# A local-attention stack with a second attention beside it, on 8 cores: the softmax maximum subtracted by a matmul in PSUM, and the rotary product written half-exchanged

## Chip, cores and metric

One Trainium2 chip, all 8 cores, one launch. The time is device microseconds of the slowest core, median of the runs. Engines: PE is TensorE, DVE is VectorE, ACT is ScalarE, POOL is GpSimd, SP issues the DMAs.

## Reference, cut to what matters

```python
x = hidden                      # (2, 2048, 128)
xn = layernorm(x)
out = x + nystrom_attention(xn) + local_stack(xn)

def local_stack(x):             # DEPTH = 6, 16 heads of 64, window 32
    for i in range(6):
        x = attn_layer(shift_tokens(x), Wqkv[i], ...) + x
        x = ffn_layer(shift_tokens(x), ...) + x
    return x

def attn_layer(x, Wqkv, qs, ksc, Wo):
    q, k, v = split(x @ Wqkv)                        # 16 heads of 64
    q = l2norm(q) * qs; k = l2norm(k) * ksc
    q = q * cos * scale + rotate_half(q) * sin * scale
    k = k * cos / scale + rotate_half(k) * sin / scale
    # each window of 32 queries sees its own and the previous window's keys
    sim = where(mask, -max, einsum('bhwie,bhwje->bhwij', q, k2) * 8)
    return softmax(sim) @ v2 @ Wo
# rotate_half(x) = concat(-x2, x1)
```

## The kernel before

Each core has a slab of 640 tokens (5 tiles of 128) with a halo tile before it and recomputes what the windows reach back to, so the cores do not talk. First comes the Nystrom attention's setup with its pseudo-inverse; then the main loop, which the change touches, over 31 tiles (6 in the first layer, 5 in each of the other five). A tile is split in two **units** of 8 heads (half 0 and half 1): 62 units.

The main loop is a software pipeline written out by hand. Step `s` calls, on every engine, the stages in a fixed order, each for its own unit: `at(k)` is unit `s - k`, so a unit goes through stages 0 to 8 in nine steps. The engines meet only through semaphores: `after(eng, sem, n)` waits until `sem` has been raised n + 1 times. Stages 6, 7 and 8 (the feed-forward net, FFN) run once a tile: at(6) and at(8) in **odd** steps, at(7) in **even** ones. So two steps, a pair, are the period of the pattern.

What a unit goes through, with the profile's lines:
- at(0): PE projects q, k and v, three fp32r matmuls of 512 columns each (L1230 to L1232, high and low parts), v only after q has been read (`q_used`). ACT squares q and k (L948, L960). DVE multiplies q and k from PSUM with the cosine table into `rc` and the sine table into `rs` (L1129, four products of 512 elements a step), sums the squares (L1169, L1173) and makes the inverse norms `r` (L1197, L1204, L1213). POOL adds the exchanged halves of `rs` to `rc` (L908, four additions of 256 elements a step).
- at(1): POOL multiplies by `r` (L885). PE transposes q (L1307) and k (L1359); ACT copies them to `qb` (L972) and `kb` (L1008).
- at(2): PE puts the mask (L1249, bf16) and the scores (L1253) into the PSUM bank `bS`. DVE takes the maximum of each head (L1086) and subtracts it from the scores into `e` in SBUF (L1102). ACT takes the exponential in place (L964). DVE sums and inverts (L1178, L1181), POOL multiplies (L921).
- at(3) to at(5): PE transposes `e` (L1300), ACT copies (L987); PE multiplies by v (L1334), ACT copies `oT` (L993); PE projects (L1370).
- at(6): DVE adds to the stream (L1080), PE transposes (L1287), DVE makes the statistics (L1137, L1157, L1163) and, at the end of the step, `xn` (L1221). at(7): PE transposes `xn` (L1291), ACT copies it (L979), PE multiplies by W1 (L1239). at(8): ACT's Gelu with a table load before and after (L934, L938), DVE L1094, PE L1317, DVE L1062.

ACT's order in a step, shortened: Gelu, q square, halo, k square, exponential, copy of q (L972), xnT, pT (L987), oT, kb, logarithms, xs, vtok, and in 30 of the units a cast of the next layer's weights (L1051). PE's: scores, q and k projections, L1287 or L1291, L1300, L1307, L1317, L1334, v projection, L1359, L1370, L1239. DVE's: L1080, maximum, L1094, subtraction, L1137, q rotation, L1062, L1157, k rotation, L1163, sum of squares, L1173, L1178, L1181, L1197 and the small ones, L1221. POOL's: L885, weight parts (L896) or tables (L206), rotation, xs_lo (L915), L921.

There is one bank `bS`, so the scores of a unit wait until the previous unit's have been read:

```python
after(pe, sub_done, u.g - 1)
nc.tensor.matmul(bS[:, :], identb[:, :], mask[...], start=True, stop=True)
```

Of the kernel before, what the change touches and what calls it, by code (L numbers as in the profile page):

```python
# [9 lines left out]
P = 128  # L10
BATCH, SEQ, D = 2, 2048, 128
DEPTH, HEADS, DH = 6, 16, 64
INNER = HEADS * DH
WIN = 32
WINS = P // WIN
HALF = DH // 2
# [121 lines left out]
def program(nc, hid, slab, a_wqkv, a_bqkv, a_wout, a_bout, wqkv, q_scale, k_scale, wo, ln_g, ln_b, w1, b1, w2, b2,  # L138
# [6 lines left out]
    with ctx:  # L145
# [599 lines left out]
        with ExitStack() as scope:  # L745
# [5 lines left out]
            ss0, ss = buf("ss0", [P, 2 * UH]), buf("ss", [P, 2, 2 * UH])  # L751
            lns, r0 = buf("lns", [P, 2 * UH]), buf("r0", [P, 2, 2 * UH])
            r1, r = buf("r1", [P, 2 * UH]), buf("r", [P, 2, 2 * UH])
            rc, rs = (buf(n, [P, 2, 2, UH, DH]) for n in ("rc", "rs"))
            qkn = buf("qkn", [P, 2, UH, DH])
            qb = buf("qb", [P, UP, WINS, 2, WIN])
            kb = buf("kb", [P, 2, UP, WIN + P])
            vtok = buf("vtok", [P, 2, 2, 2, 4, DH])
            v2 = buf("v2", [P, 2, WINS, 2, 4, DH])
            sm = buf("sm", [P, 2, UH])  # L760
            e = buf("e", [P, 2, UH, 2 * WIN])
            den, rden = buf("den", [P, UH]), buf("rden", [P, 2, UH])
            pT = buf("pT", [P, 2, 4, 4, 2, WIN])
# [25 lines left out]
            q_used, k_used, rot_ready = sem("q_used"), sem("k_used"), sem("rot_ready")  # L789
            qn_ready, kn_ready, qT_mm, kT_mm = sem("qn_ready"), sem("kn_ready"), sem("qT_mm"), sem("kT_mm")  # L790
            qb_ready, halo_ready, kb_ready = sem("qb_ready"), sem("halo_ready"), sem("kb_ready")
            s_mm, max_done, sub_done, e_ready = (sem(n) for n in ("s_mm", "max_done", "sub_done", "e_ready"))
            den_done, rden_ready, p_ready = sem("den_done"), sem("rden_ready"), sem("p_ready")
            pT_mm, pT_ready, av_mm, oT_ready = (sem(n) for n in ("pT_mm", "pT_ready", "av_mm", "oT_ready"))
            y_mm, y_used = sem("y_mm"), sem("y_used")
# [30 lines left out]
            with nc.Block() as block:  # L826
# [40 lines left out]
                def _(pool):  # L867
# [4 lines left out]
                    def step(at, own):  # L872
# [6 lines left out]
                        if u:  # L879

                            after(pool, r_ready, u.g)
                            after(pool, rot_ready, u.g)
                            after(pool, kT_mm, u.g - 1)
                            for k, done in enumerate((qn_ready, kn_ready)):
                                nc.gpsimd.tensor_tensor(qkn[:, k, :, :], rc[:, u.half, k, :, :],  # L885
                                                        r[:, u.half, k * UH:(k + 1) * UH].unsqueeze(2).broadcast_to([P, UH, DH]),
                                                        ALU.mult).then_inc(done, 1)
                        u = at(0)
# [13 lines left out]
                        if u:  # L902

                            for k, used in enumerate((q_used, k_used)):
                                after(pool, used, u.g)
                                for hf in range(2):
                                    dst = rc[:, u.half, k, :, hf * HALF:(hf + 1) * HALF]
                                    last = nc.gpsimd.tensor_tensor(dst, dst, rs[:, u.half, k, :, (1 - hf) * HALF:(2 - hf) * HALF], ALU.add)  # L908
                            last.then_inc(rot_ready, 1)
                        u = at(-1)  # L910
                        if u and u.half == 0:
# [15 lines left out]
                def _(act):  # L927
                    def step(at, own):
# [31 lines left out]
                            nc.scalar.activation(sq[:, UW:2 * UW], bA[1][:, :], ACT.Square).then_inc(k_sq, 1)  # L960
                        u = at(2)
                        if u:
                            after(act, sub_done, u.g)
                            nc.scalar.activation(e[:, u.half, :, :], e[:, u.half, :, :], ACT.Exp).then_inc(e_ready, 1)  # L964
                        u = at(1)
                        if u:

# [87 lines left out]
                def _(dve):  # L1055
# [9 lines left out]


                    nc.vector.memset(qb[:, :, :, :, :], 0.0)
                    nc.vector.memset(pT[:, :, :, :, :, :], 0.0).then_inc(zeros, 1)
                    nc.vector.tensor_tensor(par_halo[:, :], par[:, 0, B_B2:B_B2 + 1], earlier, ALU.mult).then_inc(f2_halo, 1)

                    def step(at, own):
# [10 lines left out]
                        u = at(2)  # L1082
                        if u:
                            after(dve, s_mm, u.g)
                            after(dve, sub_done, u.g - 2)
                            nc.vector.tensor_reduce(sm[:, u.half, :], s_view, AX.X, ALU.max).then_inc(max_done, 1)  # L1086
                        u = at(8)
                        if u and u.half == 1:
                            after(dve, f2_gelu, u.n)
# [5 lines left out]
                                    out=hb[0:n, k, :], in0=bO[0:n, k * P:(k + 1) * P], scalar=par[0:n, u.layer, B_VAL + k:B_VAL + k + 1],  # L1095
                                    in1=ge[0:n, k, :], op0=ALU.add, op1=ALU.mult)
                            last.then_inc(f2_h, 1)
                        u = at(2)
                        if u:
                            after(dve, max_done, u.g)  # L1100
                            after(dve, pT_mm, u.g - 2)
                            nc.vector.tensor_tensor(e[:, u.half, :, :], s_view, sm[:, u.half, :].unsqueeze(2).broadcast_to([P, UH, 2 * WIN]),  # L1102
                                                    ALU.subtract).then_inc(sub_done, 1)
                        t = own(2)
                        if t is not None:
                            after(dve, d_y, t)
# [13 lines left out]

                        def rotate(u, k, source, ready, done):

                            by_head = source.rearrange("p (h d) -> p h d", d=DH)
                            dve.wait_ge(f_tab, 4 * (u.layer + 1))

                            after(dve, ready, u.g)
                            after(dve, kn_ready, u.g - 2)
                            for out, i in ((rc, 2 * k), (rs, 2 * k + 1)):
                                last = nc.vector.tensor_tensor(out[:, u.half, k, :, :], by_head,  # L1129
                                                               tab[:, u.layer % 2, i, u.t:u.t + 1, :].broadcast_to([P, UH, DH]), ALU.mult)  # L1130
                            last.then_inc(done, 1)


# [92 lines left out]
                def _(pe):  # L1226
# [15 lines left out]
                    def step(at, own):  # L1242
                        u = at(2)
                        if u:

                            after(pe, qb_ready, u.g)
                            after(pe, kb_ready, u.g)
                            after(pe, sub_done, u.g - 1)
                            nc.tensor.matmul(bS[:, :], identb[:, :], mask[:, 0 if u.t == HALO_TILES else 1, :], start=True, stop=True)  # L1249
                            for c in range(UP):  # L1250
                                for w in range(WINS):
                                    i = ((c // 2 * 2 + w // 2) * 2 + c % 2) * 2 * WIN
                                    last = nc.tensor.matmul(  # L1253
                                        bS[rows(w % 2), i:i + 2 * WIN], qb[:, c, w, :, :].rearrange("p a q -> p (a q)"),
                                        kb[:, u.half, c, w * WIN:w * WIN + 2 * WIN], start=False, stop=True, skip_group_check=True)
                            last.then_inc(s_mm, 1)
# [22 lines left out]
                        if u:  # L1279
                            after(pe, k_used, u.g - 1)  # L1280
                            project(u, bA[1][:, :], INNER, k_mm)
                        u = at(6)
                        if u and u.half == 1:

# [54 lines left out]
                        if t is not None:  # L1339

                            after(pe, kb_ready, N_UNITS - 1)
                            after(pe, sub_done, N_UNITS - 1)
                            after(pe, d_oT, t - 1)
                            after(pe, d_add, t - 1)
                            after(pe, d_n, t)
                            for c in range(PAIRS):
                                last = nc.tensor.transpose(psum[:, 2 * 512 + c * P:2 * 512 + (c + 1) * P],
                                                           p1[:, t % 2, 2 * c:2 * c + 2, :].rearrange("p h m -> p (h m)"), ident)
                            last.then_inc(d_tr, 1)
# [106 lines left out]
```

## Time and profile before

| | |
|---|---|
| runs (us) | 820.55, 821.23, 847.22; median 821.23 |
| profiled execution, slowest core | span 819.2 us (cores 813.1 to 819.2) |
| profiled execution's own total | not listed apart; the median is 2.0 us over its span |
| busy share | PE 89%, DVE 82%, ACT 73%, POOL 58% |
| PE clock, mean granted | 0.981 to 0.990 of full speed |

The span runs from the first to the last instruction of a core. A busy PE is modelled, and not PE at its peak. The main loop fills about the last three quarters of the span, and its steps repeat, so one pair of steps read closely stands for most of it.

### The profile page before, as it was taken

The numbers are of one execution on the slowest core, as the hardware profiler recorded it, in microseconds if no ns is written. First come the engines' busy times: TensorE is split into PE (matmuls) and PEld (weight loads), VectorE is DVE, ScalarE is ACT, GpSimd is POOL, SyncE is SP. The second block draws the span as 40 slices with busy tenths as digits, with TensorE's granted clock in tenths as the row PEclk, the third lists the DMA queues.
The fourth block names the chain that finished last, engine by engine and source line by source line (L and its number), as shares of the span: only waits on it lengthen the run. The fifth ranks groups of instructions, "written<-read, shape, count | busy, mean of one in ns | idle before, by whom it ended". The sixth has DMA issues, their size and how long they took to land. (4 is left out here: it accounts for less than half of the span.)

```text
span 819.2 us, 21592 instructions; the slowest of 8 cores (813.1 to 819.2 us)
## 1 busy us (share of the span) xinstructions
PE 725.0 (89%) x7678; PEld 587.3 (72%) x7678; DVE 674.6 (82%) x1474; ACT 597.5 (73%) x1248; POOL 476.2 (58%) x578
## 2 busy tenths in 40 slices
PE   1789999997899998999999999999999999999994
PEld 0467769985677777777777777777777777777774
DVE  5644445558999999999999999999999999999873
ACT  1623332324888889988999889888999888888754
POOL 0500007007997677777777877777777776666310
PEclk9979999996999999999999999999999999999999
DMA  7400001002422233423232333423333322222100
GB/s 174 79 0 1 1 1 53 1 1 54 115 66 74 60 88 90 120 60 103 67 105 66 78 78 80 110 62 92 92 90 104 78 53 54 78 54 67 48 1 16
DMA packets 41466, 53.53 MB, mean 65 GB/s; under 512 B 12948, under 2 KB 19090, under 8 KB 41362
## 3 DMA queue, kind: packets, MB, share of 16 engines
q1 hardware_dynamic: 41362, 52.17, 25.0%
q8 instruction: 62, 1.02, 0.5%
q14 instruction: 42, 0.34, 0.1%
HBM read 19.31 MB, written 0.33 MB: 24 GB/s over the span
## 5 line engine op out<-in xcount | busy, mean ns | idle before, releaser
L908 POOL TENSOR_TENSOR rc<-rc,rs 128x256 f32<-128x256 f32 x248 | 174.4, 731 | 66.1 <-DVE rs L1129 66.1
L885 POOL TENSOR_TENSOR qkn<-rc,r 128x512 f32<-128x512 f32 x124 | 126.9, 1045 | 32.8 <-DVE r L1213 32.8
L1230 PE MATMUL psum<-wqkv_hi,xs_hi 128*128 128x512 f32 x186 | 88.1, 473 | 15.8 <-DVE rs L1129 11.8
L1129 DVE TENSOR_TENSOR rc<-psum,tab 128x512 f32<-128x512 f32 x124 | 84.8, 684 | 5.9 <-issue 3.3
L921 POOL TENSOR_TENSOR e<-e,rden 128x512 f32<-128x512 f32 x62 | 64.8, 1045 | 42.2 <-DVE rden L1181 42.1
L1129 DVE TENSOR_TENSOR rs<-psum,tab 128x512 f32<-128x512 f32 x124 | 84.2, 679 | 0.0
L1253 PEld LDWEIGHTS psum<-kb,qb 128*64 128x64 f32 x1984 | 62.9, 138 | 16.9 <-issue 16.9
L1232 PE MATMUL psum<-wqkv_hi,xs_lo 128*128 128x512 f32 x186 | 74.9, 403 | 0.0
L1231 PE MATMUL psum<-wqkv_lo,xs_hi 128*128 128x512 f32 x186 | 74.9, 403 | 0.0
L1169 DVE TENSOR_REDUCE ss<-sq 128x16 f32<-128x1024 f32 x62 | 74.8, 1207 | 0.0
L987 ACT COPY pT<-psum 64x512 f32<-64x512 f32 x124 | 71.6, 578 | 1.5
L972 ACT COPY qb<-psum 64x512 f32<-64x512 f32 x124 | 71.3, 575 | 1.1 <-PE psum L1307 0.4
L1253 PE MATMUL psum<-kb,qb 128*64 128x64 f32 x1984 | 71.4, 225 | 0.0
L1334 PE MATMUL psum<-pT,v 128*64 128x64 f32 x1984 | 71.4, 225 | 0.0
L1334 PEld LDWEIGHTS psum<-pT,v 128*64 128x64 f32 x1984 | 62.9, 138 | 9.0 <-issue 5.5
L1370 PE MATMUL psum<-oT,wo_sb 128*128 128x128 f32 x496 | 65.7, 275 | 1.2 <-DVE xa L1062 1.2
L1197 DVE TENSOR_TENSOR r<-r 128x16 f32<-128x16 f32 x62 | 53.0, 854 | 12.6 <-ACT r L1041 11.2
L948 ACT ACTIVATE sq<-psum 128x512 f32<-128x512 f32 x62 | 37.1, 598 | 34.3 <-PE psum L1232 34.0
L1370 PEld LDWEIGHTS psum<-oT,wo_sb 128*128 128x128 f32 x496 | 60.2, 192 | 1.8 <-issue 1.8
L1230 PEld LDWEIGHTS psum<-wqkv_hi,xs_hi 128*128 128x128 f32 x186 | 35.4, 190 | 32.6 <-DVE rs L1129 20.6
L964 ACT ACTIVATE e<-e 128x512 f32<-128x512 f32 x62 | 39.1, 630 | 26.7 <-DVE e L1102 26.7
L703 POOL MEMSET yp<- 128x1152 f32 x1 | 1.1, 1057 | 84.9 <-POOLq L493 84.9
(190 smaller groups left out, 1813.5 us busy)
## 6 DMA issues: line engine op xcount, KB each, us to landing
v<-vtok SPq DMA_DIRECT2D x186, 128.0 KB, 2.4
stage<-in_L_ffn_Wqkv SPq DMA_DIRECT2D x36, 256.0 KB, 3.0
v<-vtok SPq DMA_DIRECT2D x124, 64.0 KB, 2.1
wo_sb<-in_L_ffn_Wo SPq DMA_DIRECT2D x6, 512.0 KB, 4.3
w_sb<-in_L_ffn_W SPq DMA_DIRECT2D x6, 341.0 KB, 3.6
xtok<-in_hidden SPq DMA_DIRECT2D x2, 512.0 KB, 5.2
consts<-in_constants SPq DMA_DIRECT2D x1, 849.0 KB, 11.1
w_sb<-in_L_ffn_W SPq DMA_DIRECT2D x6, 128.0 KB
```

What stands on the lines that cost most here:

```text
L885: nc.gpsimd.tensor_tensor(qkn[:, k, :, :], rc[:, u.half, k, :, :], r[:, u.half, k * UH:(k + 1) * UH].unsqueeze(2).broadcast_to([P, UH, DH] ...
L908: last = nc.gpsimd.tensor_tensor(dst, dst, rs[:, u.half, k, :, (1 - hf) * HALF:(2 - hf) * HALF], ALU.add)
L972: last = nc.scalar.copy(qb[rows(hp), :, :, hp, :], bT[rows(hp), :].rearrange("p (c w q) -> p c w q", c=UP, w=WINS))
L987: last = nc.scalar.copy(pT[rows(x), u.half, :, :, x, :], bX[rows(x), :].rearrange("p (i j q) -> p i j q", i=4, j=4))
L1129: last = nc.vector.tensor_tensor(out[:, u.half, k, :, :], by_head, tab[:, u.layer % 2, i, u.t:u.t + 1, :].broadcast_to([P, UH, DH]), ALU.mult)
L1169: nc.vector.tensor_reduce(ss0[:, :], sq[:, :].rearrange("p (h d) -> p h d", d=DH), AX.X, ALU.add)\
L1230: nc.tensor.matmul(out_bank, xs_hi[:, u.slot, :], wqkv_hi[:, lb, c], start=True, stop=False)
L1231: nc.tensor.matmul(out_bank, xs_hi[:, u.slot, :], wqkv_lo[:, lb, c], start=False, stop=False)
L1232: nc.tensor.matmul(out_bank, xs_lo[:, u.slot, :], wqkv_hi[:, lb, c], start=False, stop=True).then_inc(done, 1)
L1253: last = nc.tensor.matmul(bS[rows(w % 2), i:i + 2 * WIN], qb[:, c, w, :, :].rearrange("p a q -> p (a q)"), kb[:, u.half, c, w * WIN:w * WI ...
L1334: last = nc.tensor.matmul(by_pair[rows(h), a, :, w, :], v2[:, u.slot, w, u.half, a * 2 + h, :], pT[:, u.half, a * 2 + w // 2, w % 2 * 2 + ...
L1370: last = nc.tensor.matmul(bY[:, 0:P], wo_sb[:, u.half * 4 + c, :], oT[:, u.slot, u.half, c, :], start=(u.half == 0 and c == 0), stop=(u.ha ...
```

## The change

Two edits, both in the main loop.

The subtraction leaves DVE. The maximum is written negated, as fp32r (`negate=True`), and a matmul with an fp32r identity adds it, spread over the 64 columns of each head, onto the scores in `bS`. ACT's exponential reads `bS` and writes `e`. The bank is free when the exponential is done (`e_ready`) and not when the subtraction is. The matmul stands in PE's order behind the k projection.

The sine product writes its halves exchanged (`::-1`), so that POOL adds whole rows: two additions of 512 elements a step.

```diff
-            rc, rs = (buf(n, [P, 2, 2, UH, DH]) for n in ("rc", "rs"))
+            rc, rs = (buf(n, [P, 2, 2, UH, 2, HALF]) for n in ("rc", "rs"))
-            sm = buf("sm", [P, 2, UH])
+            sm = buf("sm", [P, 2, UH], part)
+            identr = buf("identr", [P, P], part)
# POOL
-                                for hf in range(2):
-                                    dst = rc[:, u.half, k, :, hf * HALF:(hf + 1) * HALF]
-                                    last = nc.gpsimd.tensor_tensor(dst, dst, rs[:, u.half, k, :, (1 - hf) * HALF:(2 - hf) * HALF], ALU.add)
+                                whole = rc[:, u.half, k, :, :, :].rearrange("p h f d -> p (h f d)")
+                                last = nc.gpsimd.tensor_tensor(whole, whole, rs[:, u.half, k, :, :, :].rearrange("p h f d -> p (h f d)"), ALU.add)
# ACT, at(2)
-                            after(act, sub_done, u.g)
-                            nc.scalar.activation(e[:, u.half, :, :], e[:, u.half, :, :], ACT.Exp).then_inc(e_ready, 1)
+                            after(act, shifted, u.g)
+                            after(act, pT_mm, u.g - 2)
+                            nc.scalar.activation(e[:, u.half, :, :], bS[:, :].rearrange("p (h c) -> p h c", c=2 * WIN), ACT.Exp)\
+                                .then_inc(e_ready, 1)
# DVE
+                    nc.vector.tensor_copy(identr[:, :], ident).then_inc(zeros, 1)
...
-                            after(dve, sub_done, u.g - 2)
-                            nc.vector.tensor_reduce(sm[:, u.half, :], s_view, AX.X, ALU.max).then_inc(max_done, 1)
+                            after(dve, shifted, u.g - 2)
+                            nc.vector.tensor_reduce(sm[:, u.half, :], s_view, AX.X, ALU.max, negate=True).then_inc(max_done, 1)
...
-                        u = at(2)
-                        if u:
-                            after(dve, max_done, u.g)
-                            after(dve, pT_mm, u.g - 2)
-                            nc.vector.tensor_tensor(e[:, u.half, :, :], s_view, sm[:, u.half, :].unsqueeze(2).broadcast_to([P, UH, 2 * WIN]),
-                                                    ALU.subtract).then_inc(sub_done, 1)
...
-                            for out, i in ((rc, 2 * k), (rs, 2 * k + 1)):
-                                last = nc.vector.tensor_tensor(out[:, u.half, k, :, :], by_head,
-                                                               tab[:, u.layer % 2, i, u.t:u.t + 1, :].broadcast_to([P, UH, DH]), ALU.mult)
+                            for out, i in ((rc[:, u.half, k, :, :, :], 2 * k), (rs[:, u.half, k, :, ::-1, :], 2 * k + 1)):
+                                last = nc.vector.tensor_tensor(out, by_head,
+                                                               tab[:, u.layer % 2, i, u.t:u.t + 1, :].rearrange("p t (f d) -> p t f d", f=2)
+                                                               .broadcast_to([P, UH, 2, HALF]), ALU.mult)
# PE
-                            after(pe, sub_done, u.g - 1)
+                            after(pe, e_ready, u.g - 1)
...
+                        u = at(2)
+                        if u:
+                            pe.wait_ge(zeros, 1)
+                            after(pe, max_done, u.g)
+                            nc.tensor.matmul(bS[:, :], identr[:, :], sm[:, u.half, :].unsqueeze(2).broadcast_to([P, UH, 2 * WIN]),
+                                             start=False, stop=True, skip_group_check=True).then_inc(shifted, 1)
```

## Rows read from the trace of the kernel before

**Rows 1.** Windows view, 500 to 600 us: busy us of each engine, clock, DMA.

```profile
core 0: us, PE busy (x) PEld busy (x) DVE busy (x) ACT busy (x) POOL busy (x), PEclk, DMA share, GB/s
500.00:600.00 100.00, 92.53 (x1102) 75.02 (x1102) 94.73 (x213) 90.28 (x192) 77.03 (x93) 1.00 0.32 83
```

**Rows 2.** Waits view, whole span: total us, times, longest.

```profile
ACT e L964 <- DVE e L1102: 26.7, 31, 3.0
```

**Rows 3.** Timeline, a pair of steps without weight casts: start, length, engine, line.

```profile
562.35 0.68 DVE L1129 TENSOR_TENSOR rc<-psum,tab 128x512 f32<-128x512 f32 x1
563.79 1.42 POOL L908 TENSOR_TENSOR rc<-rc,rs 128x256 f32<-128x256 f32 x2
565.70 0.14 DVE L1163 TENSOR_SCALAR ve<-mv 128x1 f32<-128x1 f32 x1
565.86 1.41 POOL L908 TENSOR_TENSOR rc<-rc,rs 128x256 f32<-128x256 f32 x2 [0.66 <-DVE rs L1129]
566.99 0.38 PE L1249 MATMUL psum<-mask,identb 128*128 128x512 bf16 x1 [0.73 <-issue]
567.01 0.30 DVE L1173 TENSOR_SCALAR ss<-ss 128x16 f32<-128x16 f32 x1
568.30 0.99 DVE L1197 TENSOR_TENSOR r<-r 128x16 f32<-128x16 f32 x1 [0.17 <-ACT r L1041]
569.53 0.17 DVE L1213 SCALAR_TENSOR_TENSOR r<-r 128x16 f32<-128x16 f32 x1
569.64 0.40 PE L1232 MATMUL psum<-wqkv_hi,xs_lo 128*128 128x512 f32 x1
570.14 0.68 DVE L1086 TENSOR_REDUCE sm<-psum 128x8 f32<-128x512 f32 x1
570.28 0.33 PE L1291 MATMUL psum<-consts,xn 128*128 128x128 f32 x1 [0.24 <-DVE xn L1221]
570.85 0.69 DVE L1102 TENSOR_TENSOR e<-psum,sm 128x512 f32<-128x512 f32 x1
570.88 0.66 PE L1307 MATMUL psum<-consts,qkn 128*128 128x128 f32 x4
571.58 0.63 ACT L964 ACTIVATE e<-e 128x512 f32<-128x512 f32 x1 [0.83 <-DVE e L1102]
572.12 1.16 ACT L972 COPY qb<-psum 64x512 f32<-64x512 f32 x2
580.27 0.60 ACT L948 ACTIVATE sq<-psum 128x512 f32<-128x512 f32 x1
580.96 0.69 DVE L1129 TENSOR_TENSOR rc<-psum,tab 128x512 f32<-128x512 f32 x1
```

**Rows 4.** Timeline, the same places in a pair with weight casts.

```profile
505.50 0.69 DVE L1129 TENSOR_TENSOR rc<-psum,tab 128x512 f32<-128x512 f32 x1 [0.28 <-issue]
513.30 0.68 DVE L1086 TENSOR_REDUCE sm<-psum 128x8 f32<-128x512 f32 x1
515.28 1.16 ACT L972 COPY qb<-psum 64x512 f32<-64x512 f32 x2
524.63 0.69 DVE L1129 TENSOR_TENSOR rc<-psum,tab 128x512 f32<-128x512 f32 x1 [0.27 <-issue]
```

**Rows 5.** Timeline, PE: a projection that comes out of a wait.

```profile
572.79 0.50 PE L1230 MATMUL psum<-wqkv_hi,xs_hi 128*128 128x512 f32 x1 [0.17 <-DVE rs L1129]
573.13 0.40 PE L1231 MATMUL psum<-wqkv_lo,xs_hi 128*128 128x512 f32 x1
573.37 0.39 PE L1232 MATMUL psum<-wqkv_hi,xs_lo 128*128 128x512 f32 x1
```

**Rows 6.** Lines view: line, engine, operation, count, busy us, mean ns, idle before.

```profile
L908 POOL TENSOR_TENSOR rc<-rc,rs 128x256 f32<-128x256 f32 x248 | 174.4, 731 | 66.1 <-DVE rs L1129 66.1
L1129 DVE TENSOR_TENSOR rs<-psum,tab 128x512 f32<-128x512 f32 x124 | 84.2, 679 | 0.0
L896 POOL TENSOR_TENSOR wqkv_lo<-stage,wqkv_hi 128x512 fp32r<-128x512 f32 x30 | 38.3, 1277 | 0.0
```

More of the change, by code:

```diff
@@ L791, in program @@
             qb_ready, halo_ready, kb_ready = sem("qb_ready"), sem("halo_ready"), sem("kb_ready")
-            s_mm, max_done, sub_done, e_ready = (sem(n) for n in ("s_mm", "max_done", "sub_done", "e_ready"))
+            s_mm, max_done, shifted, e_ready = (sem(n) for n in ("s_mm", "max_done", "shifted", "e_ready"))
             den_done, rden_ready, p_ready = sem("den_done"), sem("rden_ready"), sem("p_ready")
@@ L884, in step @@
                             for k, done in enumerate((qn_ready, kn_ready)):
-                                nc.gpsimd.tensor_tensor(qkn[:, k, :, :], rc[:, u.half, k, :, :],
+                                nc.gpsimd.tensor_tensor(qkn[:, k, :, :], rc[:, u.half, k, :, :, :].rearrange("p h f d -> p h (f d)"),
                                                         r[:, u.half, k * UH:(k + 1) * UH].unsqueeze(2).broadcast_to([P, UH, DH]),
@@ L1067, in _ @@
                     nc.vector.memset(qb[:, :, :, :, :], 0.0)
-                    nc.vector.memset(pT[:, :, :, :, :, :], 0.0).then_inc(zeros, 1)
+                    nc.vector.memset(pT[:, :, :, :, :, :], 0.0)
+                    nc.vector.tensor_copy(identr[:, :], ident).then_inc(zeros, 1)
                     nc.vector.tensor_tensor(par_halo[:, :], par[:, 0, B_B2:B_B2 + 1], earlier, ALU.mult).then_inc(f2_halo, 1)
@@ L1121, in rotate @@
                         def rotate(u, k, source, ready, done):
-                            by_head = source.rearrange("p (h d) -> p h d", d=DH)
+                            by_head = source.rearrange("p (h f d) -> p h f d", f=2, d=HALF)
                             dve.wait_ge(f_tab, 4 * (u.layer + 1))
@@ L1341, in step @@
                             after(pe, kb_ready, N_UNITS - 1)
-                            after(pe, sub_done, N_UNITS - 1)
+                            after(pe, e_ready, N_UNITS - 1)
                             after(pe, d_oT, t - 1)
```

## The prediction

> **What bounds the kernel now.** The page's engine line gives no engine a wide lead over the whole span. The windows view over 100 us of the main loop [rows 1] is closer: DVE 94.7, PE 92.5, ACT 90.3, POOL 77.0 us busy. Three engines lie within 5 us of each other, so busy time does not say who sets the pace, and an engine made lighter may only go idle. The waits view [rows 2] has the first hint: ACT stands 26.7 us in all before the exponential for DVE's subtraction, 31 times, so once in two steps.
>
> So I followed a pair of steps in the timeline [rows 3]. Its period is the distance between two q rotations of odd steps, 562.35 to 580.96 = 18.61 us. Walking back from the second: it starts 0.69 after ACT's square at 580.27, which is the end of an unbroken row of ACT work from the exponential at 571.58 on. That exponential waits for DVE's subtraction (570.85), which waits for the maximum (570.14), and DVE has no idle time from 562.35 to there but 0.17 before L1197, which the lock below hides. This is a ring in three arcs:
> - DVE, q rotation of the odd step to maximum of the even step: 570.14 - 562.35 = 7.79
> - maximum, subtraction, exponential, start of the copy of qT (L972): 572.12 - 570.14 = 1.98
> - ACT, from L972 on through two table loads to the square, and DVE's next rotation: 580.96 - 572.12 = 8.84
>
> Sum 18.61. In pairs with weight casts the same places read [rows 4] 7.80, 1.98 and 9.35, sum 19.13: only ACT's arc is longer. Everything outside the ring costs nothing until it becomes late.
>
> **Taking the subtraction out of the odd step** (DVE L1102, 0.69 long [rows 3], about 0.6 from its start to the next one's) is not worth its time: the q rotation behind it starts at 580.96, 0.69 after the square it needs has started, and that square takes 0.60; with the subtraction gone it could start only about 0.05 sooner. In the cast pair it already sat 0.28 idle [rows 4]. I count 0. DVE will show some 0.6 us of new idle time there.
>
> **In the even step** the subtraction is on the ring, and a matmul takes its place. This is the main term. PE's order puts the shift behind the k projection and ahead of three things: the transpose of xn (L1291), the transposes of e (L1300) and of q (L1307). Now PE has its last projection matmul at 569.64 and goes on at 570.28, long before the maximum is over (570.14 + 0.68 = 570.82). With the change it must stand until then, and all three come behind. The copy of qT (L972), next in ACT's order after the exponential, needs L1307. From the start of the maximum:
> - maximum 0.69, semaphore to PE 0.05 (L1291 starts 0.06 after xn's end)
> - shift to next matmul: 0.34, as a projection matmul of the same 512 columns and type has when it comes out of a wait [rows 5]; 0.23 as in the stream
> - L1291 to L1307 0.60 [rows 3], of which I take 0.55, since L1291 is then no longer the one that comes out of a wait
> - L1307 to its end 0.60 to 0.66, semaphore to ACT 0.05
>
> The middle is 2.30 against 1.98: +0.32 a pair (from 2.18 to 2.38, so +0.20 to +0.40). The exponential itself is early: with the shift's own 0.50 [rows 5] and 0.04 to ACT it could begin 0.69 + 0.05 + 0.50 + 0.04 = 1.28 after the maximum's start, where it now begins 1.44 after. The 0.16 gains nothing, since ACT then waits for qT. Read from PSUM I take it to cost what it did (0.63; the square reads PSUM in 0.60 [rows 3]); it is hidden in that wait either way.
>
> **The rotation on POOL.** L908 has 4 additions of 256 elements a step, 731 ns each; they become 2 of 512. The weight subtraction L896 is the same kind of work, two full inputs of 512, at 1277 [rows 6]. So 2.55 against 2.92 us a step. POOL has 23% idle, so this counts only where DVE waits for it. It does so at two places. L1173 (16 elements) at 567.01 ends with L908's end, 567.27, not after its own 0.17. The second addition starts at 565.86 whatever its size; with 1.28 it ends at 567.14, and L1173's followers (L1178, reciprocal, POOL's L921, and L1197, which ends with L921) all come 0.10 to 0.13 sooner. That is on the ring: -0.10. In the even step the four additions follow each other and L1173 would gain up to the whole 0.37; but the ring is in ACT there, so 0.
>
> L1173 and L1197 are held by a running POOL instruction: L1197 takes 0.99 where L1213, as small, takes 0.17 just behind it, when POOL is silent [rows 3]. The Trainium skill, page SBUF — State Buffer, section Who interferes with whom, says that VectorE and GpSimd share a port pair which whoever comes first keeps for its whole instruction. By that rule fewer but longer additions can also hurt: see the rival below. The rows above agree with the rule.
>
> **The rotation on DVE.** Four products a step keep their 512 elements; the sine one writes its halves in reversed order, and all have runs of 32. No row has DVE writing backwards. Nearest are the cosine and sine products themselves, 0.68 us [rows 3, 6], which read the same sources. I take 0. The upper bound is an estimate: +0.10 for each of the four that are on the ring, a little over the 0.08 by which 0.68 exceeds the 0.60 between their starts, so up to +0.4 a pair. Below 0 nothing speaks, since the element count stays.
>
> **PE's own load** rises by 0.23 to 0.34 a step, 0.6 a pair, plus the stand of about 0.9 in the even step. Before the even step's scores it has 0.73 idle (566.99, waiting for ACT's kb); carried through the order of PE I find about 0.5 us left there. So PE does not become the bound, but it is near. The scores now wait for e_ready instead of sub_done; between the two lie the v projection, the transposes of k and the output projection in PE's order, so the exponential is long over. Behind that wait stand the projections, which have the same margin. The identity's extra copy on DVE happens once, 0.2 us, beside the fill.
>
> **The sum.** +0.32 - 0.10 = +0.22 a pair. Of the 31 pairs (62 units) the 4 that fill the 8-step pipeline do not have the ring (without the FFN's stages; there I let the subtraction's 0.6 and PE's new wait cancel), so 27: +5.9 us. At the end the other attention's tiles lie between; there PE and ACT set the pace, I count 0. The profiled execution spans 819.2 us and has no total of its own here; the median of the runs is 2.0 over that. So 819.2 + 5.9 + 2.0 = 827.
>
> **Rivals.**
> 1. *Only the exponential matters.* If the transposes of q are not late for ACT (PE reaches them sooner than I think), the middle falls to 1.28 + 0.54 = 1.82, -0.16, and with POOL -0.26 a pair: 821.2 - 7.0 = 814. For it: L1307 now ends at 571.54, 0.58 before L972. Against: the sum of starts above.
> 2. *DVE was the bound.* Then all its 0.60 to 0.72 a step comes off, 1.3 a pair, and 0.1 at POOL: 821.2 - 38 = 783. For it: 95% busy. Against: the ACT row without a gap, and the 0.28 that DVE waited before the q rotation.
> 3. *Slower: the longer hold of POOL.* If an addition starts so that a small DVE operation of the odd step (L1163 at 565.70, between the two additions; or L1173) meets its beginning, DVE is held up to 1.28 instead of 0.73: +0.55 a pair, 15 us, and with the forecast's +5.9 this is 842. It decides once the first addition starts later than 565.70 - 1.28 = 564.42; it starts at 563.79, so 0.6 us is missing. The rule of the page named above gives the same price.
> 4. *It does not do all it says*: reversed writes cost 0.10 each, or POOL gains nothing from the merge. Then +0.32 to +0.7 a pair: 830 to 840.
>
> **How the numbers follow.** Forecast 827 (0.56), rival 1 at 814 (0.17), rival 2 at 783 (0.09), rival 3 at 842 (0.07), rival 4 at 830 to 840 (0.11). The unknown sizes of the forecast (0.20 to 0.40 less 0.10, times 27) give 824 to 829. The range takes in rivals 1 and most of 4: 810 to 838, leaving 0.17 out. Two per cent, about what a measurement can tell from no change, is 16.4 us: faster is rival 2 and a tail of rival 1, 0.11; slower is rival 3 and the edge of rival 4, 0.09; the rest 0.80.
>
> **What would show it.** In the new profile: PE idle about 0.8 us before the shift in even steps, and L972 there waiting for L1307; DVE well under 90 in the 100 us window, ACT no busier; a pair at 18.8 and 19.35 us; L908 at 1277 ns; both products of L1129 at 680. A wrong ring shows as a pair under 18.4 with DVE still above 90, and costly reversed writes as a sine product over 750 ns.

## The result, and the profile after

The change made the kernel slower by 1.2%: 831.06 us, the median of its runs, against 821.08 for the kernel before on the same chip; ratio 1.012, with a 95% interval of 1.0105 to 1.0135. The profiled execution spans 829.2 us against 819.2. The prediction had 827 in a range of 810 to 838, and "within 2%" as the likeliest case.

First the windows view of the kernel after, over the same 100 us as [rows 1] (length, then busy us of PE, PE's weight loads, DVE, ACT and POOL, the granted clock as a share of full speed, the DMA share and GB/s):

```profile
500.00:600.00 100.00, 88.40 (x1089) 75.70 (x1100) 84.67 (x196) 87.85 (x188) 74.06 (x73) 1.00 0.33 87
```

The change did to VectorE what it set out to do: 84.7 us busy where it had 94.7 [rows 1]. The fall of TensorE from 92.5 to 88.4 must not be read the same way. This core's trace holds none of the 62 mask matmuls (L1247, 376 ns each where they are recorded); the weight loads in front of them are all there. Core 5 has the records in both traces, and the windows view of its 26 whole pairs of the main loop reads, before and after:

```profile
252.27:743.52 491.25, 453.02 (x5410) 368.15 (x5409) 466.10 (x1043) 438.34 (x935) 366.45 (x449) 1.00 0.31 80
256.52:754.49 497.97, 452.12 (x5463) 376.87 (x5462) 416.70 (x990) 439.17 (x935) 351.77 (x344) 1.00 0.30 79
```

TensorE is busy as long as before, although it has the 52 shift matmuls in addition, and ScalarE is too; VectorE has lost a tenth of its work and GpSimd a little; and the same pairs take 6.7 us longer. Had one only the busy shares, this would look like a relief; it is a delay.

Next the timeline of a pair of steps without weight casts, core 0 (start, length, engine, line, operation, tiles, and in brackets the idle time before it and what ended that). It answers to [rows 3]. In the kernel after, L1126 is the rotation, L1171 the small operation that was L1173, L1195 was L1197, L1089 the maximum, L1284 the new shift, L1295, L1304 and L1311 the transposes of xn, e and q, L965 the exponential and L974 the copy of qT.

```profile
683.71 0.69 DVE L1126 TENSOR_TENSOR rc<-psum,tab 128x512 f32<-128x512 f32 x1 [0.75 <-ACT sq L948]
687.24 1.27 POOL L908 TENSOR_TENSOR rc<-rc,rs 128x512 f32<-128x512 f32 x1 [0.87 <-DVE rs L1126]
688.38 0.17 DVE L1171 TENSOR_SCALAR ss<-ss 128x16 f32<-128x16 f32 x1
689.46 1.04 POOL L921 TENSOR_TENSOR e<-e,rden 128x512 f32<-128x512 f32 x1 [0.17 <-DVE rden L1179]
689.63 0.90 DVE L1195 TENSOR_TENSOR r<-r 128x16 f32<-128x16 f32 x1 [0.25 <-ACT r L1043]
690.99 0.40 PE L1230 MATMUL psum<-wqkv_hi,xs_lo 128*128 128x512 f32 x1
691.38 0.68 DVE L1089 TENSOR_REDUCE sm<-psum 128x8 fp32r<-128x512 f32 x1
692.21 0.45 PE L1284 MATMUL psum<-sm,identr 128*128 128x512 f32 x1 [0.83 <-DVE sm L1089]
692.50 0.27 PE L1295 MATMUL psum<-consts,xn 128*128 128x128 f32 x1
692.61 0.60 PE L1304 MATMUL psum<-consts,e 128*128 128x128 f32 x4
692.70 0.60 ACT L965 ACTIVATE e<-psum 128x512 f32<-128x512 f32 x1 [0.61 <-PE psum L1284]
693.05 0.60 PE L1311 MATMUL psum<-consts,qkn 128*128 128x128 f32 x4
693.73 1.18 ACT L974 COPY qb<-psum 64x512 f32<-64x512 f32 x2 [0.43 <-PE psum L1311]
701.01 0.38 PE L1284 MATMUL psum<-sm,identr 128*128 128x512 f32 x1
702.59 0.69 DVE L1126 TENSOR_TENSOR rc<-psum,tab 128x512 f32<-128x512 f32 x1 [0.75 <-ACT sq L948]
```

The period is 702.59 - 683.71 = 18.88 us, against 18.61 before [rows 3]. The same three arcs can be read off:

- DVE, q rotation of the odd step to the maximum of the even step: 691.38 - 683.71 = 7.67 (before 7.79)
- from the maximum to the copy of qT: 693.73 - 691.38 = 2.35 (before 1.98)
- ACT, from there to the square, and the next q rotation: 702.59 - 693.73 = 8.86 (before 8.84)

The middle shows where the 0.37 sits. PE stands 0.83 before the shift, waiting for the maximum; the transposes queue behind it; ACT's exponential runs early (1.32 after the maximum's start, where it was 1.44 [rows 3]), and then ACT stands 0.43 for the transposes of q, which it did not do before. In the odd step the shift (701.01) comes without a wait, and DVE, relieved there of its subtraction, simply waits 0.75 for ACT's square before it rotates q.

The waits view says the same of the whole span (waiting operation, what ended the wait: total us, times, longest):

```profile
PE psum L1284 <- DVE sm L1089: 24.4, 30, 1.3
ACT qb L974 <- PE psum L1311: 13.0, 31, 0.4
DVE rc L1126 <- ACT sq L948: 17.8, 21, 2.5
```

30 and 31 times: once in two steps. And the lines view (count, then busy us, mean ns, idle before), for the operations of [rows 6]:

```profile
L908 POOL TENSOR_TENSOR rc<-rc,rs 128x512 f32<-128x512 f32 x124 | 157.4, 1281 | 80.1 <-DVE rs L1126 80.1
L1126 DVE TENSOR_TENSOR rs<-psum,tab 128x512 f32<-128x512 f32 x124 | 84.4, 681 | 0.0
```

GpSimd's additions are half as many and 1281 ns each (2 x 731 before), and the sine product that writes its halves in exchanged order costs 681 ns, where it cost 679 in order [rows 6].

**Where the 10.0 us of span went**, on the slowest core of each, by the starts of operations in the two timelines. L915 is GpSimd's first subtraction in the main loop; the ring's first pair is the one that begins with the q rotation of step 9, the first step with all stages:

| stretch | before | after | difference |
|---|---|---|---|
| start to the first L915 (code that the change leaves alone) | 184.75 | 183.33 | -1.4 |
| from there to the first q rotation | 2.95 | 5.06 | +2.1 |
| from there to the first maximum | 12.32 | 11.88 | -0.4 |
| from there to the ring's first pair (the pipeline fills) | 58.80 | 60.88 | +2.1 |
| from there to the last odd q rotation, 26 pairs | 491.12 | 498.06 | +6.9 |
| from there to the end | 69.26 | 69.99 | +0.7 |

The 26 pairs grow by 0.267 us each: 18.60 became 18.87 without casts, 19.11 became 19.38 with them (medians). So 7 of the 10 us are the ring, and 3 are at its two sides. The first stretch differs by some 6 us between the cores of one execution (178.4 to 184.8 before, 178.9 to 183.3 after), so its -1.4 says nothing about the change. The others hold on all eight cores: from L915 to the first q rotation 2.95 to 2.96 before and 5.05 to 5.06 after, the fill 58.7 to 59.8 and 60.1 to 61.2, the end 69.3 to 69.6 and 69.9 to 70.2.

### The profile page after: what moved, and what is told of

Read it like the earlier page. It is cut to its first block and busy times, and to the rows that moved or that the text cites. A ratio compares the mean times of both kernels' runs of the same rounds, so it can differ in the third digit from the quotient of the medians.

```text
span 829.2 us, 21531 instructions; the slowest of 8 cores (824.3 to 829.2 us)
## 1 busy us (share of the span) xinstructions
PE 710.7 (86%) x7678; PEld 597.8 (72%) x7740; DVE 619.2 (75%) x1413; ACT 599.1 (72%) x1248; POOL 461.8 (56%) x454
## 5 line engine op out<-in xcount | busy, mean ns | idle before, releaser
L908 POOL TENSOR_TENSOR rc<-rc,rs 128x512 f32<-128x512 f32 x124 | 157.4, 1281 | 80.1 <-DVE rs L1126 80.1
L1126 DVE TENSOR_TENSOR rc<-psum,tab 128x512 f32<-128x512 f32 x124 | 85.1, 686 | 29.5 <-ACT sq L948 17.8
L1228 PE MATMUL psum<-wqkv_hi,xs_hi 128*128 128x512 f32 x186 | 88.4, 475 | 10.8 <-DVE rs L1126 5.2
L921 POOL TENSOR_TENSOR e<-e,rden 128x512 f32<-128x512 f32 x62 | 64.8, 1045 | 41.2 <-DVE rden L1179 41.2
L1126 DVE TENSOR_TENSOR rs<-psum,tab 128x512 f32<-128x512 f32 x124 | 84.4, 681 | 0.0
L974 ACT COPY qb<-psum 64x512 f32<-64x512 f32 x124 | 71.9, 580 | 13.8 <-PE psum L1311 13.0
L1195 DVE TENSOR_TENSOR r<-r 128x16 f32<-128x16 f32 x62 | 34.5, 556 | 41.4 <-ACT r L1043 41.3
L1228 PEld LDWEIGHTS psum<-wqkv_hi,xs_hi 128*128 128x128 f32 x186 | 35.7, 192 | 24.8 <-DVE rs L1126 8.2
L965 ACT ACTIVATE e<-psum 128x512 f32<-128x512 f32 x62 | 37.1, 598 | 20.8 <-PE psum L1284 20.7
L724 DVE TENSOR_TENSOR ti<-idc,psum 128x256 f32<-128x256 f32 x72 | 30.4, 422 | 23.4 <-PE psum L662 22.3
```

What stands on the lines that cost most here:

```text
L908: last = nc.gpsimd.tensor_tensor(whole, whole, rs[:, u.half, k, :, :, :].rearrange("p h f d -> p (h f d)"), ALU.add)
L974: last = nc.scalar.copy(qb[rows(hp), :, :, hp, :], bT[rows(hp), :].rearrange("p (c w q) -> p c w q", c=UP, w=WINS))
L1126: last = nc.vector.tensor_tensor(out, by_head, tab[:, u.layer % 2, i, u.t:u.t + 1, :].rearrange("p t (f d) -> p t f d", f=2) .broadcast_to ...
L1228: nc.tensor.matmul(out_bank, xs_hi[:, u.slot, :], wqkv_hi[:, lb, c], start=True, stop=False)
```

## Experiments

Nine kernels, each timed against the kernel before. The arcs are medians in us over the pairs without casts, in the order DVE, middle, ACT; the pair is given without and with casts.

**The shift alone**, with the old rotation: the change without this part of it.

```diff
-for out, i in ((rc[:, u.half, k, :, :, :], 2 * k), (rs[:, u.half, k, :, ::-1, :], 2 * k + 1)):
+for out, i in ((rc, 2 * k), (rs, 2 * k + 1)):
...
-    last = nc.gpsimd.tensor_tensor(whole, whole, rs[:, u.half, k, :, :, :]..., ALU.add)
+    for hf in range(2):
+        dst = rc[:, u.half, k, :, hf * HALF:(hf + 1) * HALF]
+        last = nc.gpsimd.tensor_tensor(dst, dst, rs[:, u.half, k, :, (1 - hf) * HALF:(2 - hf) * HALF], ALU.add)
```

> The shift matmul alone, with the rotation of the kernel before (four additions of 256 on POOL, no reversed write). Ring theory: the middle arc (maximum of the even step to the copy of qT) stays at the changed kernel's 2.34, the DVE arc goes back from 7.68 to 7.79, so a pair without casts is 18.98 and the kernel is about 3 us slower than the changed one: 834. Rival (the merge of POOL's additions bought nothing): 831, the same as the changed kernel.

Measured: 833.88 us against 821.36, ratio 1.0159 (1.0138 to 1.0179). Arcs 7.79, 2.34, 8.85; pair 18.99 and 19.49. The first arc is that of the kernel before, the second that of the kernel after. One row of its timeline shows why the first is back:

```profile
691.25 0.29 DVE L1171 TENSOR_SCALAR ss<-ss 128x16 f32<-128x16 f32 x1
```

It is drawn out to 0.29 again, as L1173 was with 0.30 [rows 3], where the kernel after has 0.17: GpSimd's two short additions end later than its one long one.

**The rotation alone**: the kernel before, with the exchanged sine product and the merged additions; the subtraction stays on DVE.

```diff
-for out, i in ((rc, 2 * k), (rs, 2 * k + 1)):
+for out, i in ((rc[:, u.half, k, :, :, :], 2 * k), (rs[:, u.half, k, :, ::-1, :], 2 * k + 1)):
...
-    for hf in range(2):
-        last = nc.gpsimd.tensor_tensor(dst, dst, rs[...], ALU.add)
+    last = nc.gpsimd.tensor_tensor(whole, whole, rs[:, u.half, k, :, :, :]..., ALU.add)
```

> The exchanged sine product and POOL's two additions alone, DVE still subtracts. Ring theory: DVE arc 7.68 instead of 7.79, middle 1.98 as before, a pair without casts 18.49; over 26 pairs -2.9 us: 818. Rival (a reversed write or the longer additions cost something): 821 or more.

Measured: 818.99 against 821.36, ratio 0.9979 (0.9969 to 0.999). Arcs 7.68, 1.98, 8.84; pair 18.50 and 19.00. Its additions take 1281 ns and its sine product 681, as in the kernel after.

So the rotation is a small gain by itself, -2.4 us. The first arc alone gives 26 x 0.11 = 2.9; the fill takes about 1 back, as it is 59.8 to 60.5 on the eight cores here. The two parts add up: +12.5 for the shift and -2.4 for the rotation make +10.1, and the change measured +10.0.

**The shift in one kind of unit only.** The maximum that the ring passes through belongs to a unit of the even step (half 0). Two kernels, both with the new rotation, let one half take the matmul and the other the old subtraction on DVE:

```diff
 u = at(2)
-if u:
+if u and u.half == 1:      # the other kernel: u.half == 0
     after(pe, max_done, u.g)
     nc.tensor.matmul(bS[:, :], identr[:, :], sm[:, u.half, :]..., start=False, stop=True)
...
+if u and u.half != 1:      # the other kernel: u.half != 0
+    nc.vector.tensor_tensor(e[:, u.half, :, :], s_view, sm2[:, :]..., ALU.subtract).then_inc(sub_done, 1)
...                         # the maximum, the exponential and the wait for bS follow each half's way
```

The one with the shift in half 1 alone:

> Merged rotation; the units of half 1, whose scores come in odd steps, are shifted by the matmul, those of half 0 are still subtracted by DVE. Ring theory: the odd step's subtraction was not on the ring and neither is its matmul, so the pair is that of the rotation alone, 18.49, and the time 818 to 819. Rival theory (every matmul added to PE costs the same wherever it stands; the changed kernel's loss without the rotation's gain is 13 us for 62): half of it, 818 + 6.5 = 824.5, pair 18.7.

Measured: 820.43, ratio 0.9992 (0.9982 to 1.0003). Arcs 7.68, 1.98, 8.83; pair 18.48 and 18.99. Its timeline at the q rotations at both ends of a pair and the maximum and copy of qT between them (L980 is that copy here):

```profile
674.58 0.69 DVE L1142 TENSOR_TENSOR rc<-psum,tab 128x512 f32<-128x512 f32 x1 [0.85 <-issue]
682.26 0.68 DVE L1099 TENSOR_REDUCE sm<-psum 128x8 f32<-128x512 f32 x1
684.24 1.16 ACT L980 COPY qb<-psum 64x512 f32<-64x512 f32 x2
693.06 0.69 DVE L1142 TENSOR_TENSOR rc<-psum,tab 128x512 f32<-128x512 f32 x1 [0.85 <-issue]
```

0.85 us idle in front of each q rotation, where the kernel with the rotation alone has 0.19 to 0.30: the 0.6 that the odd step's subtraction took have become idle time of DVE, and the pair is the one of the rotation alone, within 0.02. That subtraction was worth nothing on the ring. The run is still 1.4 us longer than the rotation alone and misses the expected 818 to 819. Its 26 pairs give none of that, they are 0.9 shorter together (487.5 against 488.4); the loop's start does, with the 2.1 us between L915 and the first q rotation that the kernel after has too.

The one with the shift in half 0 alone:

> Merged rotation; only the units of half 0, whose scores come in even steps, are shifted by the matmul. Ring theory: all the loss is here, pair 18.87 and 19.38 as in the changed kernel, 829 to 831. Rival theory (each matmul costs the same): 824.5, pair 18.7.

Measured: 831.0, ratio 1.0129 (1.0103 to 1.0154). Arcs 7.68, 2.34, 8.85; pair 18.87 and 19.38. The same places:

```profile
702.23 0.69 DVE L1142 TENSOR_TENSOR rc<-psum,tab 128x512 f32<-128x512 f32 x1 [0.30 <-issue]
709.90 0.68 DVE L1096 TENSOR_REDUCE sm<-psum 128x8 fp32r<-128x512 f32 x1
710.73 0.46 PE L1303 MATMUL psum<-sm,identr 128*128 128x512 f32 x1 [0.79 <-DVE sm L1096]
712.25 1.17 ACT L980 COPY qb<-psum 64x512 f32<-64x512 f32 x2 [0.43 <-PE psum L1330]
```

This is the whole loss of the change, with half of its edit. 26 x 0.37 = 9.6 of the 12.0 us between it and the rotation alone are the middle arc.

**The shift behind the transposes of e.** If the loss is the place in PE's order and not the matmul, moving it helps, and the middle should come to the 1.82 that the prediction's first rival asked for.

```diff
-u = at(2)                  # was ahead of the transposes of xn, e and q
-if u:
-    after(pe, max_done, u.g)
-    nc.tensor.matmul(bS[:, :], identr[:, :], sm[:, u.half, :]...).then_inc(shifted, 1)
...
 last.then_inc(pT_mm, 1)    # the transposes of e
+u = at(2)
+if u:
+    after(pe, max_done, u.g)
+    nc.tensor.matmul(bS[:, :], identr[:, :], sm[:, u.half, :]...).then_inc(shifted, 1)
```

> The changed kernel with one move: in PE's order the shift matmul stands behind the transposes of e and not ahead of L1291. Ring theory: PE fills the wait for the maximum with xn's and e's transposes, so the copy of qT starts 1.86 after the maximum (0.83 to the shift, 0.49 to the exponential, 0.54 to the copy) instead of 2.34; pair 7.68 + 1.86 + 8.85 = 18.39, and with the slower start of the changed kernel 817 to 819. Rival (the loss is PE's added work, or the exponential reading PSUM): no change from 831.

Measured: 815.3, ratio 0.9922 (0.9908 to 0.9936), better than the 817 to 819 expected, which had reckoned with the slow fill of the kernel after. Arcs 7.68, 1.81, 8.83; pair 18.32 and 18.83. From its timeline (core 1; here L1289 is xn, L1298 e, L1304 the shift, L1311 q):

```profile
695.40 0.68 DVE L1089 TENSOR_REDUCE sm<-psum 128x8 fp32r<-128x512 f32 x1
695.54 0.33 PE L1289 MATMUL psum<-consts,xn 128*128 128x128 f32 x1 [0.15 <-DVE xn L1219]
695.71 0.60 PE L1298 MATMUL psum<-consts,e 128*128 128x128 f32 x4
696.23 0.45 PE L1304 MATMUL psum<-sm,identr 128*128 128x512 f32 x1
696.52 0.60 PE L1311 MATMUL psum<-consts,qkn 128*128 128x128 f32 x4
696.72 0.60 ACT L965 ACTIVATE e<-psum 128x512 f32<-128x512 f32 x1 [0.63 <-PE psum L1304]
697.21 1.17 ACT L974 COPY qb<-psum 64x512 f32<-64x512 f32 x2
```

The shift starts 0.83 after the maximum's start, exactly as in the kernel after, so the exponential starts as early as there. But PE spends the time before it on the transposes of xn and e instead of standing, only the transposes of q are left behind it, and the copy of qT follows the exponential without a wait. Against the rotation alone (818.99), the same matmul costs 12 us in one place (831.06) and gains 3.7 in another (815.3). The stretch in which the pipeline fills is back too: 58.83 here, and 58.0 to 59.8 over the cores.

**ACT's arc is the longest: take a copy off it.** With the shift behind e, DVE has time again. The copy of the values (vtok) of half 0 goes from ACT to DVE, behind the reciprocal of the even step.

```diff
 u = at(0)
-if u:
+if u and u.half == 1:
     nc.scalar.copy(vtok[:, u.slot, :, u.half, :, :], ...)
...
+u = at(0)
+if u and u.half == 0:
+    ...                    # the same waits as on ACT
+    nc.vector.tensor_copy(vtok[:, u.slot, :, u.half, :, :], bA[0][:, :]...).then_inc(v_raw, 1)
```

> As the run before, and in even steps DVE and not ACT copies the values of half 0 out of PSUM, behind its reciprocal, where the changed kernel's DVE is idle 0.9 to 1.7 us. Ring theory: ACT's arc loses one copy, 8.85 - 0.48 = 8.37, pair 17.9, about 805. Rival 1 (DVE's 0.6 us more goes on the ring): 817. Rival 2 (PE is the next bound, some 17.5 of work and waits a pair): 808 to 811.

Measured: 806.76, ratio 0.9824 (0.9809 to 0.984). The ACT arc is 8.35, 0.48 less; the DVE arc is 7.68 in some pairs and 7.90 in others; the pair is 17.84 to 18.07 and 18.35 to 18.57. So the ring of [rows 3] also tells where time can be had.

**The same copy, in the kernel before.** By the prediction DVE was not the bound there but near it, so 0.6 more on it should have eaten most of what ACT wins.

> The kernel before with the same copy moved to DVE, the subtraction still on DVE. Ring theory: in pairs without casts DVE's own order is just as long as ACT's arc, so nothing is won (18.6); in pairs with casts only the 0.28 that DVE idles there: 817 to 821. Rival (ACT alone sets the pace): 0.48 a pair, 808.

Measured: 814.19, ratio 0.9917 (0.9903 to 0.9931), better than the 817 to 821 expected: this expectation missed. From the timeline of its slowest core, 3 (here L1207 is what was L1197, and L1191 is the copy; rows between are left out):

```profile
558.15 0.67 DVE L1129 TENSOR_TENSOR rc<-psum,tab 128x512 f32<-128x512 f32 x1
563.85 0.13 DVE L1207 TENSOR_TENSOR r<-r 128x16 f32<-128x16 f32 x1
564.01 1.04 POOL L921 TENSOR_TENSOR e<-e,rden 128x512 f32<-128x512 f32 x1 [0.53 <-DVE rden L1181]
564.02 1.07 DVE L1214 SCALAR_TENSOR_TENSOR r<-r,ss 128x16 f32<-128x16 f32 x1
572.05 0.69 DVE L1191 COPY vtok<-psum 128x512 f32<-128x512 f32 x1
576.50 0.67 DVE L1129 TENSOR_TENSOR rc<-psum,tab 128x512 f32<-128x512 f32 x1
```

DVE has no idle time in the whole pair (none of its rows there carries a bracket), and its window reads 97.3 us busy in 100: here DVE is the bound, which it was not before. What I had left out is what a bound engine gets rid of. In the kernel before, L1197 waits for ACT 0.17 in the odd step [rows 3] and 0.32 in the even one, this row of the timeline of [rows 3]:

```profile
576.80 0.83 DVE L1197 TENSOR_TENSOR r<-r 128x16 f32<-128x16 f32 x1 [0.32 <-ACT r L1041]
```

With ACT lighter both waits vanish. So the pair is not 18.61 + 0.60 but 18.61 - 0.49 + 0.60 = 18.72, and some pairs are 0.2 to 0.4 shorter still: in the one shown L1207 slips in ahead of GpSimd's L921, takes 0.13, and only the next small operation is held to L921's end. Pairs with casts fall from 19.11 to 18.54 to 18.74, since the casts are ACT's. The Trainium skill, page SBUF — State Buffer, section Who interferes with whom, states that the order of issue decides which of VectorE and GpSimd blocks the other. These rows look like it: the operation at 563.85, ahead of L921, is not held, and the one at 564.02, behind it, is.

**The subtraction on DVE or on PE, once ACT is lighter.** The rotation alone, with the same copy on DVE:

> The exchanged sine product and DVE's copy of half 0's values, DVE still subtracts. Ring theory: DVE has no idle time left in such a kernel, so it sets the pace by itself; it gains the 0.1 to 0.3 us a pair that POOL's merged additions hold it less: 18.1 to 18.25 a pair without casts, 809 to 812. The difference to the kernel with the shift behind the transposes of e and the same copy (806.8) is what the shift is worth once DVE is full. Rival (the shift is worth nothing): 807.

Measured: 809.17 against 821.63, ratio 0.9844 (0.9824 to 0.9864), pair 18.05 to 18.24 and 18.50. Beside the kernel with the shift behind e and the same copy (0.9824) this is some 2 us behind, and the two intervals overlap. The matmul in its good place gains 3.7 us without the copy; with it the gain in time is smaller and not settled by these runs. In the ring it is plain: 26 pairs take 477.1 us here and 474.1 there, and the difference in time is less because only the kernel with the shift pays the 2.1 us at the loop's start.

**One more operation off ACT.** The kernel with the shift behind e and the copy on DVE, and the scaled copy xnT too, behind the k rotation:

```diff
-nc.scalar.activation(xnT[:, :], bF[:, P:2 * P], ACT.Identity,
-                     scale=par[:, u.layer, B_G:B_G + 1], bias=par[:, u.layer, B_B:B_B + 1]).then_inc(f2_xT, 1)
...
+nc.vector.tensor_scalar(xnT[:, :], bF[:, P:2 * P], par[:, x.layer, B_G:B_G + 1], par[:, x.layer, B_B:B_B + 1],
+                        ALU.mult, ALU.add).then_inc(f2_xT, 1)
```

> Shift behind the transposes of e, values of half 0 and also the scaled copy of xn's transpose on DVE. Ring theory: ACT's arc loses another 0.36, pair 17.5 to 17.7, 798 to 802. Rival (DVE is now full in the even step, or PE, which had some 1.0 us idle a pair, is the bound): 804 to 807.

Measured: 800.13, ratio 0.9739 (0.9721 to 0.9756), 2.6% faster than the kernel before and, by the medians, 3.7% faster than the changed one: it beats both. Its window, and a pair on core 6 (L1156 is the moved xnT, L1189 the moved copy; rows between are left out):

```profile
500.00:600.00 100.00, 93.30 (x1146) 79.66 (x1157) 94.81 (x221) 89.13 (x191) 78.52 (x77) 1.00 0.34 89
```

```profile
676.50 0.69 DVE L1120 TENSOR_TENSOR rc<-psum,tab 128x512 f32<-128x512 f32 x1
687.31 0.40 DVE L1156 TENSOR_SCALAR xnT<-psum,par 128x128 f32<-128x128 f32 x1
689.85 0.69 DVE L1189 COPY vtok<-psum 128x512 f32<-128x512 f32 x1
694.14 0.69 DVE L1120 TENSOR_TENSOR rc<-psum,tab 128x512 f32<-128x512 f32 x1
```

The pair is 17.64, and DVE again has no idle time in it. Its busy share, 94.8, is the share of the kernel before [rows 1]: there it went with a pair of 18.61 that ACT and the waits set, here with one of 17.64 that DVE sets. That holds for such pairs only: others without casts take 17.50 and have one wait of 0.25 for ACT, and those with casts take 18.30, with DVE idle 0.47 before the q rotation.

## Why the prediction was right, and where it was not

It named the sign, the class (within 2%) and the mechanism; the size was 4 us short of the measured 831.06. Its steps outside the ring were wrong: the copy of the identity at 0.2 us, and the fill and the end at nothing.

**The ring.** Right. The three arcs of [rows 3] are there after the change, and each part of the change moves one arc and leaves the other two: the shift alone the middle (7.79, 2.34, 8.85), the rotation alone DVE's (7.68, 1.98, 8.84).

**The odd step's subtraction is worth nothing.** Right: shown by the kernel that shifts half 1 only, with the pair of the rotation alone (18.48 against 18.50) and the 0.6 as idle time.

**The even step's middle, +0.32.** Right in mechanism, a little small: +0.37, inside its bounds. Term by term, with the rows of the pair above: maximum to shift 0.83 for 0.74 (the signal from DVE to PE takes 0.15, not the 0.05 taken from the transpose of xn); shift to the next matmul 0.29 for 0.34; on to the transposes of q 0.55 for 0.55; to the copy of qT 0.68 for 0.65 to 0.71. The first was 0.09 too small and the second 0.05 too large, so a part of the misses cancels; both had been taken from other operations, the transpose of xn and a projection matmul.

**GpSimd, -0.10.** Right: -0.11, with L908 at 1281 ns for the 1277 taken from the weight subtraction. L921 starts 5.75 after the q rotation, where it was 5.86, by this row of the timeline of [rows 3]:

```profile
568.21 1.05 POOL L921 TENSOR_TENSOR e<-e,rden 128x512 f32<-128x512 f32 x1 [0.26 <-DVE rden L1181]
```

**Reversed writes at 0.** Right: 681 ns against 679.

**The identity's copy, 0.2 us once.** Wrong. The copy itself takes 0.16, but in all seven kernels that have it the main loop starts 2.1 us later, and in none of the four that do not; the last section has the rows. In the 10.0 us of the span it is partly hidden, as the setup before it happened to be 1.4 shorter on the slowest core.

**The fill and the end at 0.** Wrong, and with the identity's copy the main part of the 4 us. The ring came to 26 x 0.267 = +6.9 against the forecast's 27 x 0.22 = +5.9, so 1 us of the miss is there. The step that failed is "there I let the subtraction's 0.6 and PE's new wait cancel": the fill lost 2.1 us, the end 0.7. In the fill the maxima start later and later behind those of before: from the third on by 0.4, 1.2, 1.5, 1.8, 1.9 and 1.7 us (for example 223.01 and 224.24, 248.01 and 249.94), so most steps there grow by about 0.3 and one by 0.8. Which edit does it is only partly shown. One kernel's fill differs by about 1 us between cores, in the last one below by 1.8, so ranges over the eight cores have to be compared: 58.7 to 59.8 before, 59.8 to 60.5 with the rotation alone, 59.3 to 60.4 with the shift alone, 60.1 to 61.2 with both, and 58.0 to 59.8 with both and the shift behind e. So both edits seem to take part, and the shift's place matters; why the rotation costs anything there stays open. The end is 69.3 to 69.6 before and 69.2 to 69.6 with the rotation alone, 69.8 to 70.3 with the shift alone, and 69.4 to 69.8 with it behind e: it goes with the shift in its bad place.

**The rivals.** DVE as the bound (783) is refuted: DVE went from 94.7 to 84.7 busy and the pair got longer. It becomes true only when ACT is made lighter. The longer hold by GpSimd (842) is refuted: the DVE arc got shorter. "It does not do all it says" is refuted although the time, 831, lies in its 830 to 840: products and additions cost what the forecast said. The rival in which only the exponential matters (814) did not happen in the change, but its sum came out once the shift stood behind e: the middle is 1.81 for its 1.82, and the kernel takes 815.3. Its terms were less good than their sum: 0.83 to the shift for 0.74, then 0.49 and 0.49 for 0.54 and 0.54.

**What I did not see.** The forecast told why the shift's place is bad and did not say that the next place is good. And with DVE at 95% I took another 0.6 on it to be nearly as bad as 0.6 on the ring. An engine that waits within its own ring has those waits to spend.

## What to carry to other kernels

- Find the ring before you count an engine's load: pick an operation that returns once a period, walk back from it to itself, and write the arcs down. Here 10% of an engine's work was removed and the kernel got 1.2% slower, as the work was off the ring in one step, and its replacement stood in front of something on the ring in the other.
- When an engine with a fixed order takes over a step that must wait, the price is what is queued behind it. Put the step behind all that can run before its input is there: against the same kernel without it, the same matmul was worth +12 us in one place and -3.7 in the next.
- Stretches where the pipeline fills and drains have their own bound. To set them at zero needs the same walk as the loop. One operation of 0.16 us, done once, went with 2.1 us here.
- Before a busy share is read, look whether the operations that make it up are all on record. Here 62 matmuls missing from one core's trace made TensorE look relieved.

## What the hardware showed that I had not expected

With the identity in the kernel the main loop starts 2.1 us later. After (L915 is GpSimd's first subtraction, L1070 clears pT, L1071 is the identity's copy, L1228 the first projection):

```profile
183.33 2.56 POOL L915 TENSOR_TENSOR xs_lo<-xa,xs_hi 128x128 fp32r<-128x128 f32 x1
183.73 1.76 DVE L1070 MEMSET pT<- 128x2048 f32 x1 [0.38 <-issue]
185.42 0.16 DVE L1071 CAST identr<-consts 128x128 fp32r<-128x128 f32 x1
186.03 0.77 PE L1228 MATMUL psum<-wqkv_hi,xs_hi 128*128 128x512 f32 x1 [4.46 <-POOL xs_lo L915]
```

Before:

```profile
184.75 0.46 POOL L915 TENSOR_TENSOR xs_lo<-xa,xs_hi 128x128 fp32r<-128x128 f32 x1
185.15 1.76 DVE L1068 MEMSET pT<- 128x2048 f32 x1 [0.38 <-issue]
185.35 0.76 PE L1230 MATMUL psum<-wqkv_hi,xs_hi 128*128 128x512 f32 x1 [2.36 <-POOL xs_lo L915]
```

The same subtraction takes 2.56 us instead of 0.46, and the first projection starts 2.70 after its start instead of 0.60. It is not the clearing by itself: that begins 0.40 behind the subtraction in both, with the same 1.76. What differs is the copy behind it. On every core of the seven kernels that have the copy the subtraction takes 2.56, on every core of the four that do not 0.45 or 0.46. Why an operation that starts 2.09 later should hold it is not shown, nor whether the copy does it or the room that the identity takes in memory; GpSimd's spans are rough, but PE's wait (4.46 for 2.36) says the same. All the kernels with the shift pay this, the fastest one too.

And a signal from DVE's maximum to PE's matmul takes 0.15 us from the recorded end (691.38 + 0.68 to 692.21, and the same in the kernel with the shift behind e, 695.40 + 0.68 to 696.23), where the transpose of xn had followed its input within 0.06 [rows 3].
